# A threshold search by bits moved from DVE to signed counts on ACT and integer moves on POOL, in a Q/K projection loop

### Which function is being tuned?

```python
xn = layernorm(x)                                   # x: 4 x 1024 x 256
q, k, v = split(xn @ Wq + bq), split(xn @ Wk + bk), split(xn @ Wv + bv)   # 16 heads of 16
q, k = rope(q), rope(k)
weights = softmax(q @ k.T / sqrt(256))
attn = merge(weights @ v) @ Wo + bo
scores = softmax(xn.reshape(4096, 256) @ Wr)        # 4096 x 8 experts
G, idx = top_k(scores.T, 1024)                      # 1024 tokens of each expert
h = gelu(xn[idx] @ W1 + b1)
X_e = h @ W2 + b2
out = x + attn + zeros.at[idx].add(G * X_e)
```

### What was edited?

The candidate now moves by plus or minus a bit, or by zero, as an integer on POOL. The scores are multiplied by 2^64 when ACT copies them from PSUM. A step is: ACT sums the signs of candidate minus score over each partition, TensorE totals them with FP32 operands, ACT takes the sign of the total against a limit, POOL multiplies that sign by the bit, and POOL adds it to the candidate. ACT issues a count ahead of each cast and the sign of the total behind it. The 31st step's sign goes through a Relu before it is added. Behind the loop DVE makes one exact count (is_ge), TensorE totals it, DVE decides whether to step down by one, and POOL adds that. On TensorE the two transposes of the scores move from behind the second pass's projections to behind the first's. All four search operations of DVE leave the loop.

```diff
 BITS = 30
-STEPS = 32
+COUNTS = 31
+UP = 2.0 ** 64
 CHUNKS = P // E
...
     cand = sb("cand", [P, 1], I32)
-    gain = sb("gain", [P, 1], I32)
-    count = sb("count", [P, 1], BF16)
-    at_least = sb("at_least", [P, CHUNK], BF16)
+    move = sb("move", [P, 1], I32)
+    limit = sb("limit", [P, 1])
+    side = sb("side", [P, 1], I32)
+    count = sb("count", [P, 1])
+    group_f = sb("group_f", [P, P])
+    signs = sb("signs", [P, CHUNK], BF16)
     above, equal, run_a, run_e, fits, slot_f = (work[:, n // 2, n % 2 * CHUNK:(n % 2 + 1) * CHUNK] for n in range(6))
...
             pool.dma_start(bits_i[:, 0:BITS, :], a["c_bits"].partition_broadcast(P)).then_inc(s_bits, 16)
-            pool.memset(bits_i[:, BITS:STEPS, :], 0).then_inc(s_pool, 1)
+            pool.memset(cand[:, :], 1 << BITS).then_inc(s_pool, 1)
+            pool.memset(limit[:, :], TOK - 2 * CAP + 0.5).then_inc(s_pool, 1)
             pool.iota(tid_i[:, :], [[P, TILES]], 0, channel_multiplier=1).then_inc(s_pool, 1)
             pool.iota(e_i[:, :], [[1, E]], 0, channel_multiplier=0).then_inc(s_pool, 1)
-            pool.wait_ge(s_pool, 3)
+            pool.wait_ge(s_pool, 4)
             pool.tensor_copy(keep.tail[:, :, E], tid_i[:, :]).then_inc(s_const, 1)
...
                                base=0, pattern=[[E, CHUNKS], [0, E]], channel_multiplier=-1).then_inc(s_const, 1)
-            pool.wait_ge(s_const, 6)
+            pool.wait_ge(s_const, 5)
             pool.wait_ge(s_xlow, KC * NBLK + 2 * KC)
             pool.wait_ge(s_wlow, 2)
+            pool.sem_inc(s_cand, 1)
+
+            def next_candidate(n, last):
+                if last:
+                    pool.wait_ge(s_move, n + 1)
+                else:
+                    pool.wait_ge(s_side, n + 1)
+                    pool.tensor_tensor(move[:, :], side[:, :], bits_i[:, bass.ds(n, 1), 0], ALU.mult).then_inc(s_move, 1)
+                    pool.wait_ge(s_move, n + 1)
+                pool.tensor_tensor(cand[:, :], cand[:, :], move[:, :], ALU.add).then_inc(s_cand, 1)
+
+            with pool.Fori(0, COUNTS - 1) as n:
+                next_candidate(n, False)
+            next_candidate(COUNTS - 1, True)
+            pool.wait_ge(s_down, 1)
+            pool.tensor_tensor(thr[:, :], cand[:, :], move[:, :], ALU.add).then_inc(s_thr, 1)
         @block.vector
...
             dve.tensor_reduce(place[:, :], e_f[:, :], AX_X, ALU.add).then_inc(s_group, 1)
-            dve.wait_ge(s_group, 4)
+            dve.tensor_copy(group_f[:, :].rearrange("p (c e) -> p c e", e=E),
+                            member[:, :].unsqueeze(1).to_broadcast([P, CHUNKS, E])).then_inc(s_group, 1)
+            dve.wait_ge(s_group, 5)
             dve.tensor_scalar(place[:, :], place[:, :], float(CAP), -1.0 - NOWHERE, ALU.mult, ALU.add).then_inc(s_group, 1)
...
             last.then_inc(s_flat, 1)
-            dve.memset(thr[:, :], 0).then_inc(s_bit, 1)
-            dve.wait_ge(s_flat_t, 1)
-            dve.tensor_copy(probt[:, :], ps[:, TRN, 0:CHUNK]).then_inc(s_flat, 1)
-            dve.wait_ge(s_flat, 2)
-            dve.wait_ge(s_group, 5)
+            dve.wait_ge(s_group, 6)
             for q in range(2):
...
             dve.wait_ge(s_sin, 32)
-
-            def candidate(n):
-                dve.wait_ge(s_bit, n * 3 + 1)
-                dve.tensor_tensor(cand[:, :], thr[:, :], bits_i[:, bass.ds(n, 1), 0], ALU.bitwise_or).then_inc(s_bit, 1)
-
-            def count_of(n):
-                dve.wait_ge(s_bit, n * 3 + 2)
-                dve.tensor_scalar(at_least[:, :], probt[:, :], cand[:, :].bitcast(F32), None, ALU.is_ge, ALU.add,
-                                  accum_out=count[:, :]).then_inc(s_cnt, 1)
-
-            def taken(n):
-                dve.wait_ge(s_tot, n + 1)
-                dve.tensor_scalar(gain[:, :], ps[:, CNT, 0:1], CAP - 0.5, bits_f[:, bass.ds(n, 1)],
-                                  ALU.is_ge, ALU.mult).then_inc(s_bit, 1)
-
-            def threshold(n):
-                dve.wait_ge(s_bit, n * 3 + 3)
-                dve.tensor_tensor(thr[:, :], thr[:, :], gain[:, :], ALU.bitwise_or).then_inc(s_bit, 1)
             def remainder(t, r, w):
...
                     odd, even = ps[:, QKB[kb][1], :], ps[:, QKB[kb][0], :]
-                    candidate(t * 2)
+                    if before:
+                        dve.wait_ge(s_rope, t * 2)
                     dve.wait_ge(s_pq, t * 2 + 2)
                     dve.scalar_tensor_tensor(out=odd_sin, in0=odd, scalar=bqk[:, q, 1:2], in1=sin[:, pos],
                                              op0=ALU.add, op1=ALU.mult).then_inc(s_prod, 1)
                     dve.scalar_tensor_tensor(out=odd_cos, in0=odd, scalar=bqk[:, q, 1:2], in1=cos[:, pos],
                                              op0=ALU.add, op1=ALU.mult).then_inc(s_prod, 1)
-                    count_of(t * 2)
                     dve.scalar_tensor_tensor(out=even_cos, in0=even, scalar=bqk[:, q, 0:1], in1=cos[:, pos],
                                              op0=ALU.add, op1=ALU.mult).then_inc(s_prod, 1)
                     dve.scalar_tensor_tensor(out=even_sin, in0=even, scalar=bqk[:, q, 0:1], in1=sin[:, pos],
                                              op0=ALU.add, op1=ALU.mult).then_inc(s_prod, 1)
-
                     dve.wait_ge(s_prod, t * 4 + 3)
                     dve.tensor_tensor(qr[:, kb, 0, :], even_cos, odd_sin, ALU.add).then_inc(s_rope, 1)
-                    taken(t * 2)
                     if before:
                         remainder(t - 1, (r + 3) % 4, 0)
-                    threshold(t * 2)
-                    candidate(t * 2 + 1)
-                    count_of(t * 2 + 1)
                     dve.wait_ge(s_prod, t * 4 + 4)
                     dve.tensor_tensor(qr[:, kb, 1, :], odd_cos, even_sin, ALU.subtract).then_inc(s_rope, 1)
                     if before:
                         remainder(t - 1, (r + 3) % 4, 1)
-                    taken(t * 2 + 1)
-                    threshold(t * 2 + 1)
             pairs(0, True)
...
                 remainder(PAIRS - 1, 3, w)
-            dve.wait_ge(s_bit, STEPS * 3 + 1)
+            dve.wait_ge(s_cand, COUNTS + 1)
+            dve.tensor_scalar(signs[:, :], probt[:, :], cand[:, :].bitcast(F32), None, ALU.is_ge, ALU.add,
+                              accum_out=count[:, :]).then_inc(s_cnt, 1)
+            dve.wait_ge(s_tot, COUNTS + 1)
+            dve.tensor_scalar(move[:, :], ps[:, CNT, 0:1], CAP - 0.5, 1.0, ALU.is_ge, ALU.subtract).then_inc(s_down, 1)
+            dve.wait_ge(s_thr, 1)
             dve.tensor_scalar(above, probt[:, :], thr[:, :].bitcast(F32), None, ALU.is_gt, ALU.add,
...
                 act.copy(parts[:, r % 2, w, 0, :], qr[:, r % 2, w, :]).then_inc(s_q1, 1)
-            def pairs(b):
+            def count_sides(n):
+                act.wait_ge(s_cand, n + 1)
+                act.activation(signs[:, :], probt[:, :], ACT.Sign, scale=-1.0, bias=cand[:, :].bitcast(F32),
+                               accum_out=count[:, :]).then_inc(s_cnt, 1)
+
+            def side_of(n):
+                act.wait_ge(s_tot, n + 1)
+                act.activation(side[:, :], ps[:, CNT, 0:1], ACT.Sign, scale=-1.0, bias=limit[:, :]).then_inc(s_side, 1)
+
+            def up_or_not():
+                act.wait_ge(s_side, COUNTS)
+                act.wait_ge(s_cand, COUNTS)
+                act.activation(move[:, :], side[:, :], ACT.Relu).then_inc(s_move, 1)
+
+            def pairs(b, last):
                 for r in range(4):
                     t = b * 4 + r
                     for w in range(2):
+                        more = not (last and r == 3 and w == 1)
+                        if more:
+                            count_sides(t * 2 + w)
                         first(t, r, w)
-
-            pairs(0)
-            with act.Fori(0, B - 1) as b:
-                pairs(b + 1)
+                        if more:
+                            side_of(t * 2 + w)
+                        if last and t % 4 == 3 and w == 0:
+                            up_or_not()
+            act.wait_ge(s_flat_t, 1)
+            act.activation(probt[:, :], ps[:, TRN, 0:CHUNK], ACT.Copy, scale=UP).then_inc(s_flat, 1)
+            act.wait_ge(s_flat, 2)
+            pairs(0, False)
+            with act.Fori(0, B - 2) as b:
+                pairs(b + 1, False)
+            pairs(B - 1, True)
         @block.tensor
...
                 pe.wait_ge(s_cnt, n + 1)
-                pe.matmul(ps[:, CNT, 0:1], group[:, :], count[:, :], start=True, stop=True).then_inc(s_tot, 1)
+                pe.matmul(ps[:, CNT, 0:1], group_f[:, :], count[:, :], start=True, stop=True).then_inc(s_tot, 1)
             for r in range(2):
                 for w in (1, 0):
                     project(0, r, w)
-            pe.wait_ge(s_flat, 1)
-            for half in range(2):
-                last = pe.transpose(ps[:, TRN, half * P:(half + 1) * P],
-                                    flat[:, half, :, :].rearrange("p c e -> p (c e)"), keep.ident[:, :])
```

(21 more changed lines are left out.)

### What does the profiler show before the change?

How to read it: one execution, slowest core, us unless ns; L and a number is a source line. 1 busy time by engine, 2 the same in 40 slices (tenths; PEclk the granted TensorE clock), 3 DMA queues, 4 the chain that set the end, 5 groups by cost and what they waited for, 6 DMA issues and landing times. The chain is left out here.

```text
span 1385.9 us, 24654 instructions
## 1 busy us (share of the span) xinstructions
PE 1233.2 (89%) x7302; PEld 725.3 (52%) x7302; DVE 1072.0 (77%) x1524; ACT 739.1 (53%) x1303; POOL 505.8 (36%) x474
## 2 busy tenths in 40 slices
PE   5776638999999999999999999998799999999997
PEld 4553323333333333333333333334688998899897
DVE  6879988788888888888888888862676577557753
ACT  4521111677777777777777777785332323322320
POOL 4220006766667766640000000001534453545443
PEclk9788755899999999999999999999999999999999
DMA  6333353132222231221111110003725424543422
GB/s 184 106 66 141 147 199 107 47 84 79 73 72 74 75 89 55 83 65 46 43 35 43 43 54 26 29 1 132 228 77 126 88 58 107 114 75 80 111 31 31
DMA packets 99474, 115.10 MB, mean 83 GB/s; under 512 B 23505, under 2 KB 71388, under 8 KB 99424
## 3 DMA queue, kind: packets, MB, share of 16 engines
q1 hardware_dynamic: 76336, 92.86, 22.0%
q0 software_dynamic: 23088, 21.66, 8.5%
HBM read 67.00 MB, written 68.44 MB: 98 GB/s over the span
## 5 line engine op out<-in xcount | busy, mean ns | idle before, releaser
L1113 DVE TENSOR_REDUCE mx<-psum 128x1 f32<-128x1024 f32 x512 | 606.1, 1220 | 75.0 <-PE psum L963 74.2
L1093 ACT ACTIVATE pt<-psum 128x512 f32<-128x512 f32 x1024 | 535.6, 602 | 132.9 <-PE psum L950 130.5
L963 PE MATMUL psum<-kst,qst 48*128 48x512 f32 x1024 | 405.5, 478 | 17.1 <-DVE mx L1113 14.3
L950 PE MATMUL psum<-qst,kst 50*128 50x512 f32 x1024 | 383.4, 453 | 34.3 <-ACT pt L1093 19.6
L950 PEld LDWEIGHTS psum<-qst,kst 50*128 50x128 f32 x1024 | 169.9, 186 | 323.7 <-ACT pt L1093 299.9
L921 POOL DMA_INDIRECT slot_rows<-stage,where x256 | 250.8, 980 | 103.3 <-issue 72.0
L978 PE MATMUL psum<-pt,vgr 128*17 128x512 f32 x2048 | 272.0, 603 | 0.7 <-ACT pt L1093 0.7
L963 PEld LDWEIGHTS psum<-kst,qst 48*128 48x128 f32 x1024 | 171.8, 191 | 49.8 <-DVE mx L1113 35.9
L1295 POOL COPY turn<-heads 128x256 f32 (+1 forms) x32 | 18.7, 593 | 363.6 <-PEq L1376 346.6
L1419 PE MATMUL psum<-w_high,h_high 128*128 128x256 f32 x512 | 145.0, 283 | 0.0
L1419 PE MATMUL psum<-w_high,h_low 128*128 128x256 f32 x512 | 144.2, 282 | 0.0
(11 more groups left out here) (139 smaller groups left out, 1269.1 us busy)
## 6 DMA issues: line engine op xcount, KB each, us to landing
w<-in_W SPq DMA_DIRECT2D x16, 1024.0 KB, 6.2
qst<-q_parts SPq DMA_DIRECT2D x192, 64.0 KB
kst<-k_parts SPq DMA_DIRECT2D x192, 64.0 KB
rows<-slot_rows SPq DMA_DIRECT2D x8, 1060.0 KB, 5.7
q_parts<-parts SPq DMA_DIRECT2D x16, 512.0 KB, 2.8
k_parts<-parts SPq DMA_DIRECT2D x16, 512.0 KB, 2.8
vgr<-values SPq DMA_DIRECT2D x16, 272.0 KB, 2.5
stage<-xrow POOLq DMA_DIRECT2D x32, 132.5 KB, 2.5
```

Source lines behind the costliest of these rows:

```text
L950: pe.matmul(ps[:, TB + BANK[("tile", u * HG + n)], :], kst[rows, par, j % HP, kt // 4, kt % 4 * P:(kt % 4 + 1) * P], qst[rows, par, half, ...
L963: last = pe.matmul(ps[:, SB + 2 * (slot_of(s) % 2) + half, :], qst[rows, par, qt // 4, j % HP, qt % 4 * P:(qt % 4 + 1) * P], kst[rows, par ...
L1093: act.activation(pt[:, u % 2, j, :], ps[:, TB + BANK[("tile", u * HG + n)], :], ACT.Exp, scale=SCALE).then_inc(exp_done, 1)
L1113: dve.tensor_reduce(mx[:, qt // 4, j, qt % 4:qt % 4 + 1], ps[:, SB + 2 * (slot_of(s) % 2):SB + 2 * (slot_of(s) % 2) + 2, :] .rearrange("p ...
```

### How long did it take before?

| | before |
|---|---|
| median of 3 executions | 1389.72 us (1389.01 to 1391.18) |
| profiled execution, its time | 1387.85 us |
| profiled execution, its span | 1385.9 us |
| TensorE busy (share of the span) | 1233.2 us (89%) |
| DVE busy | 1072.0 us (77%) |
| ACT busy | 739.1 us (53%) |
| POOL busy | 505.8 us (36%) |

### What was expected?

DVE was taken to set the pace of the Q/K loop. Loop -23.5, head -3.5 and behind the loop +1.5 us sum to -25.5 us, so 1364 us, range 1354 to 1377.

### Faster or slower?

Run time went down by 2.4%.

| | before | after |
|---|---|---|
| median | 1389.37 us (4 runs, 1385.89 to 1391.18) | 1358.22 us (4 runs, 1354.12 to 1360.27) |
| ratio to before | | 0.9755, 95% interval 0.9713 to 0.9797 |
| span of the profiled execution | 1385.9 us | 1357.7 us |
| attention's first matmul starts at | 207.34 us | 170.05 us |
| from there to the end of the span | 1178.6 us | 1187.7 us |

The change made the kernel 31 us faster. Up to the start of attention the profile gains more than that, 37.3 us; behind it, in code that the change leaves alone, 9.1 us are lost again.

A forecast was written before the change was run, and what follows sets the result against it.

The forecast's parts named there:

- Main cause: Q/K loop: DVE sets the pace at 6.87 us a pass; taking the search off it makes a pass 5.4 us.
- The loop's term: Q/K loop, sixteen passes: each falls from 6.87 to 5.4 us, 23.5 us saved.
- The head: Start of the Q/K loop: DVE no longer idles 4.60 us for the transposes and starts about 3.5 us sooner.
- Behind the loop: After the Q/K loop: an exact count, a total and two moves stand alone, with hand-offs some 1.5 us more.
- What follows is otherwise the same: After the search's end: the rest of the kernel starts earlier and is unchanged, with no term in the sum.
- The way the time could have ended slower: Q/K loop: POOL hand-overs make a step longer than 3.5 us, a pass 7.2 us, about 1394 us; chance of slower 0.06.

### Why the prediction's sum was too small, though its time held

**Main cause: right.** The forecast was that DVE sets the pace of the Q/K loop and that the search's four small operations, taken off it, shorten each pass. A pass fell from 7.10 to 4.97 us, and DVE was busy 80.83 of the loop's 80.95 us afterwards. With only that DVE work put back, idle, and the search left on ACT and POOL, a pass took 6.91 us again, attention lost 30.7 of the 37.3 us by which it had started earlier, and the kernel took 1391.08 us, against 1390.51 us of the old kernel beside it. So 1.94 of the 2.13 us that a pass gained hang on DVE's work alone. The loop, from its first product to its last remainder, gave 33.8 us of the 37.3 us.

**The loop's term: mis-sized.** The forecast was 16 x (6.87 - 5.4) = 23.5 us: 27.1 us of search work off DVE, or 1.7 us a pass, less 3.6 us held back for TensorE at half clock and for the search's circle. The loop gave 33.8 us. DVE's busy time in it fell by 27.6 us (108.41 to 80.83), close to the 27.1 us; but that sum left out the fourth operation, which puts the decision into the threshold (32 times 0.155 us, 5.0 us), and comes close only because neighbouring DVE instructions overlap in the trace. The other 6.2 us is idle time of DVE between its instructions, 6.3 us in the old loop and 0.1 us in the new, for which there was no term; the 6.87 us was one pass read off the trace, and the mean was 7.10. What was held back was not needed. TensorE's granted clock was 0.97 over the shorter loop (0.73 before), and DVE waited 1.8 us in all for its products. A step of the circle took 2.02 us where nothing held it up, so two fit in a pass of 4.97 us. The better estimate lay in the old trace, in the starts of DVE's instructions (DVE alone; start us, us, engine, line, operation):

```profile
96.92 0.74 DVE L572 SCALAR_TENSOR_TENSOR xin<-psum,bqk,sin 128x512 f32<-128x512 f32 x1
97.58 0.74 DVE L574 SCALAR_TENSOR_TENSOR xin<-psum,bqk,cos 128x512 f32<-128x512 f32 x1
98.24 0.47 DVE L546 TENSOR_SCALAR_CACHE_REDUCE at_least<-probt,cand 128x256 bf16<-128x256 f32 x1
...
98.63 0.75 DVE L577 SCALAR_TENSOR_TENSOR xin<-psum,bqk,cos 128x512 f32<-128x512 f32 x1
99.30 0.74 DVE L579 SCALAR_TENSOR_TENSOR xin<-psum,bqk,sin 128x512 f32<-128x512 f32 x1
99.95 0.68 DVE L583 TENSOR_TENSOR xt<-xin 128x512 f32<-128x512 f32 x1
100.55 0.21 DVE L551 TENSOR_SCALAR gain<-psum,bits_f 128x1 int32<-128x1 f32 x1
100.69 0.68 DVE L560 TENSOR_TENSOR parts<-xt,parts 128x512 fp32r<-128x512 f32 x1
101.28 0.15 DVE L556 TENSOR_TENSOR thr<-thr,gain 128x1 int32<-128x1 int32 x1
...
102.07 0.69 DVE L591 TENSOR_TENSOR xt<-xin 128x512 f32<-128x512 f32 x1
102.67 0.68 DVE L560 TENSOR_TENSOR parts<-xt,parts 128x512 fp32r<-128x512 f32 x1
103.27 0.21 DVE L551 TENSOR_SCALAR gain<-psum,bits_f 128x1 int32<-128x1 f32 x1
```

From the start of each of the eight instructions that stay (four products, two sums, two subtractions) to the next start it is 0.59 to 0.67 us, 5.03 us together; the same pass measured 5.05 us in the changed kernel.

**The head: right, a little small.** The forecast was that DVE starts 3.5 us sooner, as it no longer waits for the two transposes; measured 4.2 us. Counted from TensorE's first projection, DVE's first product came after 6.6 us before, after 3.8 us in the old kernel with only the two transposes moved ahead of the second pass's projections, and after 3.2 us in the changed kernel. So the order of the transposes is worth 2.8 us; the last 0.6 us is what the copy of the scores and the first candidate had taken ahead of the product on DVE (0.54 us, 83.72 to 84.26). The remaining 0.7 us was there before the loop began (the first projection started at 76.89 instead of 77.63 us), and why stays open.

**Behind the loop: right in kind, half as dear.** The forecast was 1.5 us more, for an exact count, its total and the last move. They took 1.63 us on DVE, but attention's start moved only 0.7 us against the loop's end. Before, the stage's last DMA issues ended at 206.03 us, 0.93 us behind the end of DVE's last write at 205.10, and the next stage's first issue came at 206.63; after, they ended at 168.75 us, ahead of DVE's last write at 168.89, and the next stage's first issue came at 169.34. By these times the stage's end had waited for the DMA issues before, and most of the added DVE work fell into that wait.

**"What follows is otherwise the same": missed in the execution that was profiled.** From attention's first matmul on it took 9.1 us longer. The last attention group ran 39.2 us instead of 28.7, as TensorE's clock fell to half (1.2 GHz) some 12 us into it and came back only in the next stage. The windows just ahead of the fall and at it, in the changed kernel (us; busy of PE, PEld, DVE, ACT, POOL; granted clock; DMA share; GB/s):

```profile
888.00:892.00 4.00, 3.09 (x20) 0.93 (x21) 0.00 (x0) 3.37 (x7) 0.00 (x0) 1.00 0.01 2
892.00:896.00 4.00, 3.45 (x20) 0.63 (x12) 0.00 (x0) 3.32 (x7) 0.00 (x0) 0.78 0.00 0
```

The same work before, where the clock held:

```profile
928.00:932.00 4.00, 3.09 (x20) 0.93 (x21) 0.00 (x0) 3.28 (x7) 0.00 (x0) 1.00 0.01 2
```

TensorE was busy 3.09 us in both. The same changed kernel, run once more, kept the clock, took 28.6 us for that group and 1349.7 us in all. What makes the clock fall in one execution and not in another stays open. The Trainium skill, in "TensorE: Matmul & The Clock Gate" under "What's actually happening", says that the clock follows how busy TensorE has lately been. The profiles agree in so far as, in all six taken of these kernels, the clock is 1.00 from 280 us on up to this group, where TensorE has no next scores to make; but equal work ended at either level.

So 1358.22 us lay inside the forecast range, 1354 to 1377 us, by luck, because two errors pulled against each other: 10 us too little in the loop, and some 10 us of half clock late in the kernel that nobody had forecast. The profile shows that fall for one of the four executions; the mean granted clock of the four was 0.959 to 0.965, and 0.966 to 0.973 when the same kernel was run again and took 1349.7 us, below the range. Between two profiles without that fall, that of before and that of the same changed kernel run again, the span went from 1385.9 to 1348.7 us: 37.2 us, with attention starting 38.1 us earlier.

**The way the time could have ended slower** was a step of the search of more than 3.5 us, by hand-overs to and from POOL, which would hold back the casts and the projections. Measured: 2.02 us, or 3.03 us where ACT's cast waits for DVE anyway.

### What carries over to other kernels?

Where one engine is busy all the time in a loop, small operations on it cost their start-to-start time and the idle time that they bring. Moved to engines with room, they gave both back here, as the new circle of hand-overs (2.0 us for ACT, TensorE, ACT, POOL, POOL, twice a pass) fits in the loop's period. Size such a gain by what the instructions that stay take from start to start (5.03 us here, measured 5.05), and not by the busy time of those that go. Before trusting a difference of under one per cent, see whether a distant stage ran at another clock level in the two profiles.

### What did the runs show of the hardware that was not expected?

POOL's one-element moves take 0.19 us, but once in most passes 0.78 to 0.86 us: when they begin beside DVE operations with two SBUF inputs, they end with the last of them (123.73 + 0.78 us against DVE's 123.78 + 0.69 us). Beside DVE's products, which take one input from PSUM, they stay at 0.19 us (121.29 us, beside a product that starts at 121.32). The longest shows it best, in the timeline of after:

```profile
159.45 1.57 POOL L450 TENSOR_TENSOR cand<-cand,move 128x1 int32<-128x1 int32 x1 [2.40 <-ACT move L701]
159.68 1.29 DVE L563 TENSOR_TENSOR parts<-xt,parts 128x512 fp32r<-128x512 f32 x2
```

POOL's addition begins beside an earlier subtraction and ends at 161.02 us, with the end of DVE's last subtraction at 160.97 us. The Trainium skill, in "SBUF — State Buffer" under "SBUF: two separate sides", says that VectorE instructions with two SBUF inputs and GpSimd instructions share a pair of ports that one of them holds for the whole instruction; the trace agrees, with 0.19 us grown to 1.57 us. Inside the loop it costs nothing here, since two steps of 2.02 us leave the circle about a microsecond a pass to spare.
